# Loading the experts' down weights through ScalarE's queue

## What was changed

The down load of pair q+3 leaves SyncE's loop. ScalarE issues it, right behind its copy of pair q's result. The first three pairs' down weights are still loaded by SyncE, and all gate and up weights.

```diff
             for q in range(QS - 3):
                 sp.wait_ge(u_full, q + 1)
                 load_gate_up(q + 3)
-                sp.wait_ge(y_full, q + 1)
-                load_down(q + 3)
...
                 if q >= 2:
                     act.wait_ge(added, added_by["rows", q - 2])
                 act.activation(y[:, q % 2, :], yb[:, :], ACT.Copy, scale=slot_weight[:, q:q + 1]).then_inc(y_done, 1)
+                if q + 3 < QS:
+                    dst, src = down_load(q + 3)
+                    act.dma_start(dst, src).then_inc(wd_ld[q % 3], 16)
```

## The computation

```python
logits = xf @ w_router.T
top_vals, top_idx = jax.lax.top_k(logits, K)          # K = 4 of E = 64 experts
w_tok = jax.nn.softmax(top_vals, axis=-1)
...                                                   # tok_ec: up to C = 64 tokens of each expert
x_ec = xf[tok_ec]
g = jax.nn.silu(jnp.einsum('ech,ehi->eci', x_ec, w_gate))   # h = 512, i = 384
u = jnp.einsum('ech,ehi->eci', x_ec, w_up)
y = jnp.einsum('eci,eih->ech', g * u, w_down)
contrib = (y * w_ec[..., None]).reshape(-1, h)
combined = jnp.zeros_like(xf).at[tok_ec.reshape(-1)].add(contrib)
sg = jax.nn.silu(xf @ w_sh_gate)
su = xf @ w_sh_up
combined = combined + sg * su @ w_sh_down
```

## Where the time went without the edit

| what | before |
|---|---|
| median of 3 runs | 1677.98 us (1672.04 to 1679.14) |
| the profiled execution | 1675.38 us, span 1673.6 us |
| busy: TensorE, VectorE, ScalarE, GpSimd | 83%, 36%, 24%, 24% of the span |
| SyncE's queue (q1), GpSimd's (q0), ScalarE's (q10) | 232.04, 22.53, 25.17 MB |
| gate, up, down load, issue to landing (median) | 21.4, 25.5, 22.8 us |

### Its profile

One profiled execution on the slowest core, in us unless ns is written; L12 is line 12 of the kernel. 1 busy time (PEld: TensorE's weight loads), 2 busy tenths in 40 slices (PEclk: granted clock), 3 DMA queues, 4 the chain that ended last, 5 costly groups with the idle time before them and its releaser, 6 DMA issues. The chain is left out here.

```text
span 1673.6 us, 17736 instructions
## 1 busy us (share of the span) xinstructions
PE 1394.6 (83%) x6984; PEld 1001.2 (60%) x6984; DVE 594.6 (36%) x1094; ACT 409.1 (24%) x720; POOL 405.6 (24%) x353
## 2 busy tenths in 40 slices
PE   6848889893899999999945888884899999999971
PEld 4527778683687887877833656663755555555530
DVE  2323453543344415224043558565321121211110
ACT  3313232221342222222203342432211111111100
POOL 0000120110122524225132222223222333323331
PEclk9879999896999999999976989998699999999986
DMA  8964434232330200101017010015699999999985
GB/s 253 350 223 92 89 94 120 51 76 90 124 114 1 76 1 31 45 1 51 1 38 275 1 51 26 26 51 213 271 330 391 389 395 393 393 393 398 393 301 104
DMA packets 110109, 280.82 MB, mean 168 GB/s; under 512 B 18526, under 2 KB 32734, under 8 KB 109520
## 3 DMA queue, kind: packets, MB, share of 16 engines
q1 hardware_dynamic: 86608, 232.04, 38.5%
q0 software_dynamic: 10432, 22.53, 5.9%
q10 hardware_dynamic: 12992, 25.17, 4.1%
HBM read 232.02 MB, written 54.53 MB: 171 GB/s over the span
## 5 line engine op out<-in xcount | busy, mean ns | idle before, releaser
L791 POOL TENSOR_TENSOR f_h_lo<-f_h,f_h_hi 128x512 fp32r<-128x512 f32 x64 | 85.4, 1335 | 279.0 <-ACT f_h_hi L914 279.0
L972 DVE TENSOR_TENSOR f_h<-f_relu 128x512 f32<-128x512 f32 x64 | 56.7, 885 | 239.6 <-ACT f_relu L911 231.0
L102 PE MATMUL f_tb<-f_xt_hi,up_hi 128*128 128x512 f32 x256 | 103.3, 404 | 5.0 <-ACT f_relu L911 3.6
L1321 POOL DMA_INDIRECT out_tokens<-e_y,tok_scatter x32 | 46.3, 1447 | 238.9 <-ACT e_y L1807 104.0
L103 PE MATMUL f_tb<-f_xt_hi,up_lo 128*128 128x512 f32 x256 | 102.8, 402 | 0.0
L104 PE MATMUL f_tb<-f_xt_lo,up_hi 128*128 128x512 f32 x256 | 102.8, 402 | 0.0
L102 PE MATMUL f_acc<-dn_hi,f_h_hi 128*128 128x512 f32 x256 | 101.3, 396 | 0.0
L103 PE MATMUL f_acc<-dn_hi,f_h_lo 128*128 128x512 f32 x256 | 101.2, 395 | 0.0
L104 PE MATMUL f_acc<-dn_lo,f_h_hi 128*128 128x512 f32 x256 | 101.1, 395 | 0.0
L1547 PE MATMUL l_banks<-e_wd,e_ht 128*64 128x512 f32 x384 | 94.5, 629 | 3.4 <-DVE e_ht L2050 3.4
L2048 DVE TENSOR_TENSOR e_h<-e_sg,l_banks 128x384 f32<-128x384 f32 x32 | 17.7, 554 | 209.7 <-PE l_banks L1522 209.7
(11 more groups left out here) (266 smaller groups left out, 3128.2 us busy)
## 6 DMA issues: line engine op xcount, KB each, us to landing
e_wg<-in_L_ffn_w_gate SPq DMA_DIRECT2D x32, 1536.0 KB, 21.4
e_wu<-in_L_ffn_w_up SPq DMA_DIRECT2D x32, 1536.0 KB, 25.5
e_wd<-in_L_ffn_w_down SPq DMA_DIRECT2D x32, 1536.0 KB, 22.8
v_hi_d<-f_v2hi ACTq DMA_DIRECT2D x16, 512.0 KB, 4.8
v_lo_d<-f_v2lo ACTq DMA_DIRECT2D x16, 512.0 KB, 6.1
a_v_hi<-v_hi_d SPq DMA_DIRECT2D x16, 512.0 KB, 6.8
a_v_lo<-v_lo_d SPq DMA_DIRECT2D x16, 512.0 KB, 10.2
f_wq<-in_L_xattn_Wq SPq DMA_DIRECT2D x16, 256.0 KB, 3.4
```

Of the source, the lines that this page charges most:

```text
L102: pe.matmul(out, l_hi, r_hi, start=first, stop=False)
L791: pool.tensor_tensor(h_lo[:, c % 2, :], h_f[:, :], h_hi[:, c % 2, :].bitcast(F32), ALU.subtract)\
L972: dve.tensor_tensor(h_f[:, :], relu[:, :], relu[:, :], ALU.mult).then_inc(h_done, 1)
L1321: pool.indirect_dma_start(dst, bass.IndirectOffsetOnAxis(tok_scatter[:, j, q:q + 1], 0), y[j * CAP:(j + 1) * CAP, q % 2, :], None, bounds_ ...
```

## A guess before measuring

The prediction took TensorE's wait for GpSimd's chain of scatter, add and gather as the bound; about 2 us a group, 14 us over 7 groups, less a little hidden, gave 12 us more and 1690 us, range 1668 to 1714.

## Timing with the edit

New time over old: 1.0189, so slower.

The kernel with the change takes 1704.89 us (median; 1703.93 to 1712.21) against 1677.17 us for the kernel before, measured beside it: the medians differ by 27.7 us, which is 1.65%; the ratio estimated over the runs is 1.0189, 95% interval 1.0157 to 1.0221. The profiled execution's span grew from 1673.6 to 1702.2 us, by 28.6 us.

The account below looks back on a forecast made before the run.

Parts of the forecast that it names:

- Where the bound lies: Expert stage: TensorE waits not for weights but for GpSimd's gather behind scatter and add, 7 times, 23.9 us in total.
- No cost or gain from the release or from ScalarE: Down load's issue: released about where it was, ScalarE idle between copy and next SiLU; no time gained or lost.
- Two weight queues slow GpSimd's transfers: GpSimd's scatter, add and gather: a second weight queue beside SyncE's lengthens them, about 2 us a group.
- the worst case: GpSimd's chain, contention doubled all the time: scatter and gather each gain some 3.3 us, add perhaps 5, some 11 a group.
- the fraction: GpSimd's chain: down load in flight only part of the time, so a fifth of some 11 us a group, about 2.
- The strongest other side: GpSimd's queue served as before, or weights landing in gaps between gathers: chain unchanged, 1676 us; within 0.5% had chance 0.32.

## Afterwards

### Why the prediction was right in direction and wrong in size

The main cause: with the down weights on ScalarE's queue, two weight queues compete with GpSimd's transfers, and the load that the first pair of each group of four releases starts within 2.4 us of the shared expert's adding transfer. The add's median went from 11.7 to 15.1 us, the gather behind it on GpSimd's queue came later, and TensorE's wait for that gather rose from 23.9 to 47.4 us. Of these 23.5 us the adds of the seven groups brought 21.6 us and the gathers 4.1 us; the scatters gave back 2.2 us. With only the 8 loads beside the add on the second queue the kernel took 1700.95 us against 1673.8 us; with the adds shrunk to 16 of 256 rows, two queues and one took 1654.34 and 1655.36 us.

**Where the bound lies: right.** The prediction said that TensorE waits for GpSimd's gather once a group and never for weights, and that scatter, add and gather in a row set that wait. With two weight queues, shrinking the add removed nearly all of that wait (1.4 us left) and the loss with it; only then did TensorE wait for weights, 8.8 us for up loads.

**No cost or gain from the release or from ScalarE: right.** With gate, up and down loads all issued by ScalarE from pair 3 on, one weight queue again, the kernel took 1671.06 us against 1673.8 us.

**Two weight queues slow GpSimd's transfers: right, but unevenly.** The prediction let scatter, add and gather all grow. The scatters' medians stayed near 7 us, the gather's rose by 0.8 us, the add's by 3.4 us. With the adds shrunk, where the transfer share stood at 1.03 in every stretch from 1240 to 1520 us, the scatters grew too, from 6.9 and 7.0 to 7.8 and 8.1 us. The Trainium skill, "DMA: Bandwidth & Descriptors", section "Queues, rings and completion order", says that each transfer engine goes round the queues that have work. The add's lengths, 11.7 us beside one weight queue and 15.1 us beside two, agree with it.

**The step that failed is the fraction.** The prediction put the worst case at 11 us a group, took a fifth of it, 2 us, because the load is in flight for only part of the time, and trimmed the 14 us of seven groups to 12 us. Measured, TensorE's wait grew by 23.5 us, on average 3.4 us a group (23.5 / 7), three tenths of that worst case. Two things were wrong in the fraction. Such loads are in flight for most of the time: in the trace after, four in a row were issued at 1381.2, 1393.3, 1405.3 and 1428.0 us and landed 12.0, 15.6, 12.0 and 6.4 us later, so that some 42 of the 60.5 us up to the next one, the length of a group, had one in flight. And the one that matters is not spread over the group at random. Its release and the add's start both follow from the same pairs, so in each of the seven groups one load is issued between 1.2 us ahead of the add and 2.4 us behind it. The growth fell on the add, 3.1 us a group, and hardly on the rest: 0.6 us on the gather, none on the scatter. The added 5 us for the add in the worst case was too high, although a load ran beside nearly the whole of it. Nor did TensorE's own work hide any of it, as every microsecond by which the gather came later was already a microsecond of waiting. That the engines come free when the weights run out did show, but only at the end of the stage: in the last group the wait fell by 2.1 us.

**A term was missing: the clock after a wait.** In the trace after, a stretch of 7 us with TensorE idle had a granted clock of 0.72 of full speed and the next 4 us 0.50, that is, 1.2 of 2.4 GHz. The windows, as stretch, length, busy times of the engines, granted clock, transfer share and GB/s:

```profile
1408.00:1414.00 6.00, 5.82 (x43) 4.14 (x39) 0.70 (x2) 0.75 (x2) 3.65 (x3) 1.00 1.02 425
1414.00:1421.00 7.00, 0.00 (x0) 0.00 (x0) 0.42 (x1) 0.00 (x0) 1.14 (x2) 0.72 1.04 377
1421.00:1425.00 4.00, 3.78 (x14) 2.21 (x16) 2.08 (x4) 0.89 (x2) 3.04 (x3) 0.50 1.02 423
```

The down product behind that wait took 4.84 us for its 12 matmuls, where one in the trace before took 2.80 us behind a wait of 0.17 us. Part of this price was paid before the change too: the seven down products behind the waits for the gather took 24.2 us in the trace before and 30.0 us after. That is the 5.8 us by which the down matmuls' busy time over all pairs grew (94.5 to 100.3 us). The transposes between wait and down product took 1.6 us more, all in the first two groups. 23.5 + 5.8 + 1.6 = 30.9 us; the execution after was 2.2 us ahead when the first chunk's add was issued (1210.09 against 1212.24 us), earlier than any moved load, which leaves 28.7 us beside 28.6 us of span. So of the 28.6 us some 7 us are this term, which the prediction put at nothing.

**The strongest other side did not come about.** It had the engines serve GpSimd's queue as before, or the weights land in gaps between the gathers, for 1676 us. The longer add, with a load beside it in all seven groups, refutes both.

### What to carry to other kernels

Before a load is put on another queue, look for transfers on third queues that stand in the chain, and read from the timeline which of them it will run beside; an average share of the time says little when both follow in fixed steps from the same work, as here in all seven groups. Loads that land sooner are worth nothing when nobody waits for them. The Trainium skill, "DMA: Bandwidth & Descriptors", section "Issuing engines are not separate DMA queues", says that issuing from several engines saves only the issue time; here the bytes per second agree (402 to 405 GB/s with two queues and with one, adds shrunk), and the sharing cost 27.7 us with the full adds.

### What was unexpected

Fewer moved loads can cost as much as all: with only the 8 down loads beside the add on ScalarE's queue the kernel lost 27 us, with only the other 21 it lost 15 us, against 27.7 us for all 29. With the 21, the add kept its 11.9 us, but the gather behind it grew to 9.6 to 11.1 us in six of the seven groups, since the earlier end of the add brought it beside the next load.
